# Router replicas made by 32 transposes, two copies moved, and stores issued by ScalarE

### What does this kernel compute?

```python
h = gelu(cond_128 @ W0 + b0); h = gelu(h @ W1 + b1)          # 128 samples
att = softmax(h @ W2 + b2)                                    # 8 shares a sample
agg_w = einsum('bk,koi->boi', att, weight); agg_b = att @ bias_k
flat = einsum('boi,bih->boh', agg_w, x) + agg_b               # x: 128 x 64 x 1024
scores = softmax(flat @ router.T + router_bias)               # 64 experts a token
top, idx = top_k(scores, 8); w_sum = top.sum()
out = x + flat * w_sum + dense(top, idx) @ expert_bias
```

### What does the change do?

The router's replicas are no longer copied by 16 small DMAs. GpSimd writes the router's rows four times over into half of `xT_sb`, TensorE transposes 32 blocks of it into PSUM, and ScalarE copies the result to `rT4` in two instructions. VectorE's first turns of group 1 come after the first softmax, and ScalarE copies z of group 1 before it evicts the third output pair, not after. Each eviction on ScalarE is followed by a wait for it and by the issue of its store on ScalarE's own queue; SyncE's queue keeps the loads and the two half stores behind VectorE.

```diff
@@ -75,7 +75,7 @@
         aT_all = sb("aT_all", [P, NJ, C])
         row_terms = sb("row_terms", [P, 2 * NE + NJ])
         r_sum, rb_all, ab_all = row_terms[:, 0:NE], row_terms[:, NE:2 * NE], row_terms[:, 2 * NE:]
-        rT4 = sb("rT4", [P, NQ, HC, NE])
+        rT4 = sb("rT4", [P, HB, NE])
         ident = sb("ident", [P, P])
         ident_pair = sb("ident_pair", [P, C])
         r_total = sb("r_total", [NE, 1])
@@ -90,6 +90,7 @@
         cond_sb, condT_sb, w0_sb, w1_sb, h1T_sb, h2T_sb, wide = [out_sb[:, 0, P * n:P * n + P] for n in range(7)]
         att_wide = wide.rearrange("b (q k s) -> b q k s", q=NQ, k=K)
         router_sb = out_sb[0:NE, 1, :]
+        router_rows = xT_sb[0:NE, 1].rearrange("e c t r -> e (c t r)").rearrange("e (b q r) -> e b q r", b=HB, q=NQ)
         rT_sb = out_sb[:, 2, 0:HC * NE].rearrange("p (c e) -> p c e", c=HC)
         att_diag = out_sb[:, 2, HC * NE:].rearrange("p (a s j) -> p a s j", a=PAIR, s=OS)
         w_rows = out_sb[:, 3, 0:GS * C].rearrange("p (f i) -> p f i", f=GS)
@@ -202,11 +204,6 @@
                 sp.dma_start(experts_sb[C * p:C * p + C, :], expert_bias).then_inc(experts_loaded, 16)
             for j in range(GT + HG, 2 * GT):
                 load_x(j)
-            sp.wait_ge(rT_kept, 1)
-            for b in range(NQ):
-                for q in range(NQ):
-                    sp.dma_start(rT4[Q * q:Q * q + Q, b].rearrange("p c e -> p (c e)"),
-                                 rT_sb[Q * b:Q * b + Q].rearrange("p c e -> p (c e)")).then_inc(rT4_loaded, 16)
             for j in range(2 * GT, SLOTS - GT):
                 load_x(j)
             for b in range(2):
@@ -214,19 +211,12 @@
                 for j in range(SLOTS - GT + HG * b, SLOTS - GT + HG * (b + 1)):
                     load_x(j)
-            for j in range(NJ):
-                sp.wait_ge(out_kept, j + 1)
-                if j < NJ - PAIR:
-                    sp.dma_start(out_tiles[j], out_sb[:, j % OT, :]).then_inc(stored[j % OT], 16)
-                else:
-                    sp.dma_start(out_tiles[j][:, 0:BANK], out_sb[:, j % OT, 0:BANK]).then_inc(stored[j % OT], 16)
-                    sp.wait_ge(last_kept, j - NJ + PAIR + 1)
-                    sp.dma_start(out_tiles[j][:, BANK:H], out_sb[:, j % OT, BANK:H]).then_inc(stored[j % OT], 16)
-                if j % PAIR == PAIR - 1:
-                    for k in range(j - PAIR + 1, j + 1):
-                        if k + SLOTS < NJ:
-                            sp.wait_ge(out_done, k + 1)
-                            load_x(k + SLOTS)
+            for k in range(NJ - SLOTS):
+                sp.wait_ge(out_done, k + 1)
+                load_x(k + SLOTS)
+            for j in range(NJ - PAIR, NJ):
+                sp.wait_ge(last_kept, j - NJ + PAIR + 1)
+                sp.dma_start(out_tiles[j][:, BANK:H], out_sb[:, j % OT, BANK:H]).then_inc(stored[j % OT], 16)
             for k in range(OT):
                 sp.wait_ge(stored[k], 16 * (NJ // OT) + (16 if k >= OT - PAIR else 0))
@@ -237,6 +227,8 @@
             pool.affine_select(out=ident[:], in_=ident[:], compare_op=ALU.not_equal, fill=1.0, base=0,
                                pattern=[[-1, P]], channel_multiplier=1).then_inc(consts_set, 1)
             pool.memset(ones[:], 1.0).then_inc(consts_set, 1)
+            pool.wait_ge(router_loaded, 16)
+            pool.tensor_copy(router_rows, router_sb.rearrange("e (b r) -> e b r", r=Q).unsqueeze(2).to_broadcast([NE, HB, NQ, Q])).then_inc(rows_set, 1)
             pool.wait_ge(small_kept, 1)
             for u, (start, n) in enumerate(UNITS):
@@ -301,15 +293,20 @@
                 act.wait_ge(out_bias_ready, unit_of(j) + 1)
                 if j >= OT:
                     act.wait_ge(stored[j % OT], 16 * (j // OT))
-                if j == 2:
-                    act.wait_ge(rT4_loaded, 16 * NQ * NQ)
                 act.wait_ge(out_done, j + 1)
                 nc.scalar.activation(out_sb[:, j % OT, cols], out_bank(j)[:, cols], ACT.Identity, bias=out_bias[:, j % KEEP:j % KEEP + 1],
                                      scale=w_sum[:, j % KEEP:j % KEEP + 1]).then_inc(out_kept, 1)
+                act.wait_ge(out_kept, j + 1)
+                act.dma_start(out_tiles[j][:, cols], out_sb[:, j % OT, cols]).then_inc(stored[j % OT], 16)
             def keep_pair(g, pair):
                 keep_out(FIRST[g] + 2 * pair)
                 keep_out(FIRST[g] + 2 * pair + 1)
+
+            def keep_rT4(half):
+                act.wait_ge(rT4_done, half + 1)
+                nc.scalar.activation(rT4[:, HB // 2 * half:HB // 2 * (half + 1)],
+                                     p_ps[:, 2 * BANK * half:2 * BANK * (half + 1)].rearrange("p (b e) -> p b e", e=NE), ACT.Copy).then_inc(rT4_kept, 1)
             def keep_mats(tiles, first, h, done, kept):
                 act.wait_ge(done, 1)
@@ -354,13 +351,15 @@
             keep_first_zp(1)
             keep_first_sT(0)
             keep_first_z(1)
+            keep_rT4(0)
+            keep_rT4(1)
             keep_pair(0, 0)
             exponentials(1)
             keep_pair(0, 1)
             keep_first_sT(1)
             keep_zp(1)
+            keep_z(1)
             keep_pair(0, 2)
-            keep_z(1)
             keep_pair(0, 3)
             exponentials(2)
             keep_zp(2)
@@ -446,12 +445,8 @@
             dve.wait_ge(dve_consts, 2)
             nc.vector.tensor_tensor(att_diag, attT_ps.rearrange("r (j a) -> r a j", a=PAIR).unsqueeze(2).to_broadcast([P, PAIR, OS, NJ]),
                                     own_slice[:].unsqueeze(1).unsqueeze(3).to_broadcast([P, PAIR, OS, NJ]), ALU.mult).then_inc(diag_ready, 1)
-            for j in range(1, 5):
+            for j in range(1, GT - 1):
                 keep_first(j)
-            turn_pair(1, 0, 0)
-            turn_pair(1, 1, 0)
-            keep_first(5)
-            keep_first(6)
             dve.wait_ge(early_kept, 2 * HH)
             dve.wait_ge(small_kept, 1)
@@ -518,12 +513,13 @@
             begin(0)
             softmax(0)
+            turn_pair(1, 0, 0)
             turn_pair(1, 0, 1)
+            begin(1)
             turn_pair(1, 0, 2)
-            begin(1)
             turn_pair(1, 0, 3)
-            for pair in range(1, GT // 2):
-                turn_pair(1, 1, pair)
+            dve.wait_ge(rT4_done, 2)
+            turn(1, 1)
             softmax(1)
             turn(2, 0)
             turn(2, 1)
@@ -546,8 +542,7 @@
                 pe.wait_ge(xT_ready[half], g)
                 if half == 0:
                     if g == 1:
-                        pe.wait_ge(rT4_loaded, 16 * NQ * NQ)
-                        pe.wait_ge(zp_kept, 2)
+                        pe.wait_ge(rT4_kept, 2)
                     else:
                         pe.wait_ge(z_kept, g + 1)
                         pe.wait_ge(logits_kept, g + 1)
@@ -558,7 +553,7 @@
                         for s in range(2):
                             block_of_h = HB // 2 * half + 2 * m + s
                             last = nc.tensor.matmul(p_ps[NE * s:NE * s + NE, BANK * q:BANK * q + Q * GT],
-                                                    rT4[Q * q:Q * q + Q, block_of_h % NQ, block_of_h // NQ, :],
+                                                    rT4[Q * q:Q * q + Q, block_of_h, :],
                                                     xT_sb[Q * q:Q * q + Q, half, 2 * m + s].rearrange("p t r -> p (t r)"),
                                                     start=(half == 0 and m == 0), stop=(half == 1 and m == HB // 4 - 1),
                                                     tile_position=(Q * q, NE * s))
@@ -588,6 +583,11 @@
                         last = nc.tensor.matmul(into[rows, NE * t:NE * t + NE], aT_all[rows, start + t, :],
                                                 z_sb[rows, (start + t) % GT, :], start=True, stop=True)
                 last.then_inc(logits_done, 1)
+
+            def make_rT4(half):
+                for b in range(HB // 2 * half, HB // 2 * (half + 1)):
+                    last = nc.tensor.transpose(p_ps[:, NE * b:NE * b + NE], router_rows[:, b].rearrange("e q r -> e (q r)"), ident[0:NE, 0:NE])
+                last.then_inc(rT4_done, 1)
             def turn_first(j):
                 pe.wait_ge(x_loaded[j], 16)
@@ -722,7 +722,12 @@
             pe.wait_ge(late_kept, HH)
             make_first_sT(0)
             make_first_z(1)
+            for half in range(2):
+                pe.wait_ge(first_kept[half], GT)
+            pe.wait_ge(rows_set, 1)
+            make_rT4(0)
             make_logits(1)
+            make_rT4(1)
             pe.wait_ge(experts_loaded, 16 * PAIR)
             out_pair(0, 0)
             make_half(1, 0)
```

More of the change, by code:

```diff
@@ L128, in adaln_ffn_kernel @@
         rT_done, rT_kept = sem("rT_done"), sem("rT_kept")
-        rT4_loaded = sem("rT4_loaded")
+        rows_set = sem("rows_set")
+        rT4_done, rT4_kept = sem("rT4_done"), sem("rT4_kept")
         r_total_ready = sem("r_total_ready")
```

### What did one profiled run look like?

The page is one execution under the profiler, slowest core; times in us unless marked ns, Lnnn a source line. Parts: engine busy times, 40 slices in busy tenths (PEclk is TensorE's granted clock), DMA queues, the critical chain, the costliest instruction groups (busy, mean ns, idle before and its releaser), DMA issues.

```text
span 235.9 us, 7993 instructions
## 1 busy us (share of the span) xinstructions
PE 219.0 (93%) x3482; PEld 123.1 (52%) x3482; DVE 147.9 (63%) x440; ACT 117.8 (50%) x130; POOL 30.8 (13%) x32
## 2 busy tenths in 40 slices
PE   4999888997969999999999978999999999999992
PEld 2986755451667455546554625545644665444330
DVE  2545899963599859398828894588627880590002
ACT  2547554335405444654357413654357427667672
POOL 1001212002400400024002400042002402000000
PEclk9999999999997999999999999999999999999999
DMA  5999999999970499799989997499985244476777
GB/s 171 354 412 313 332 252 361 407 412 422 406 284 3 170 367 341 289 329 368 375 295 329 358 341 277 195 346 332 407 288 216 115 181 176 188 285 252 306 289 295
DMA packets 20578, 69.79 MB, mean 296 GB/s; under 512 B 2686, under 2 KB 3200, under 8 KB 20544
## 3 DMA queue, kind: packets, MB, share of 16 engines
q1 hardware_dynamic: 20248, 69.22, 79.3%
q10 hardware_dynamic: 296, 0.07, 0.2%
HBM read 34.68 MB, written 33.55 MB: 289 GB/s over the span
## 4 chain that ended last, share of the span: by engine, by line
PE 82%; DMA 4%; SPq 4%; issue 3%; DVE 3%; ACT 2%; POOL 1%; DVEq 0%; ACTq 0%
PE out_ps L661 37%; PE p_ps L560 22%; PE p_ps L661 5%; DMA x_sb<-in_x_dram 4%; PE out_ps L663 4%; PE p_ps L571 3%; PE p_ps L588 3%; PE p_ps L577 3%; SPq L188 2%; PE p_ps L609 2%; DVE xT_sb L410 1%; ACT out_sb L307 1%; PE out_ps L577 1%; PE out_ps L665 1%; SPq L196 1%
## 5 line engine op out<-in xcount | busy, mean ns | idle before, releaser
L661 PE MATMUL out_ps<-x_sb,aT_own 64*64 64x512 f32 x228 | 106.1, 594 | 0.6 <-ACT out_sb L307 0.6
L667 PE MATMUL out_ps<-x_sb,aT_own 64*64 64x512 f32 x228 | 105.9, 595 | 0.0
L307 ACT ACTIVATE out_sb<-out_ps,out_bias,w_sum 128x1024 f32<-128x1024 f32 (+1 forms) x57 | 65.8, 1193 | 54.9 <-PE out_ps L667 54.8
L663 PE MATMUL out_ps<-experts_sb,sT_sb 64*64 64x512 f32 x192 | 89.3, 598 | 1.4 <-issue 1.4
L665 PE MATMUL out_ps<-experts_sb,sT_sb 64*64 64x512 f32 x192 | 89.3, 598 | 0.0
L410 DVE STREAM_TRANSPOSE xT_sb<-x_sb 128x1024 f32<-128x1024 f32 x56 | 65.3, 1215 | 29.0 <-DMA x_sb<-in_x_dram 28.7
L560 PE MATMUL p_ps<-xT_sb,rT 32*64 32x256 f32 x1792 | 53.3, 378 | 4.0 <-issue 4.0
L661 PEld LDWEIGHTS out_ps<-x_sb,aT_own 64*64 64x64 f32 x228 | 27.4, 133 | 53.8 <-issue 40.9
L560 PEld LDWEIGHTS p_ps<-xT_sb,rT 32*64 32x64 f32 x1792 | 41.5, 131 | 19.8 <-issue 15.0
L667 PEld LDWEIGHTS out_ps<-x_sb,aT_own 64*64 64x64 f32 x228 | 27.6, 133 | 0.0
L663 PEld LDWEIGHTS out_ps<-experts_sb,sT_sb 64*64 64x64 f32 x192 | 22.9, 132 | 3.7 <-issue 3.7
(11 more groups left out here) (107 smaller groups left out, 277.8 us busy)
## 6 DMA issues: line engine op xcount, KB each, us to landing
x_sb<-in_x_dram SPq DMA_DIRECT2D x64, 512.0 KB, 7.6
out_dram<-out_sb SPq DMA_DIRECT2D x62, 512.0 KB, 4.2
rT<-out_sb SPq DMA_DIRECT2D x16, 64.0 KB, 12.2
out_dram<-out_sb SPq DMA_DIRECT2D x4, 256.0 KB, 2.5
experts_sb<-n_L_ffn_expert_bias_dram SPq DMA_DIRECT2D x2, 256.0 KB
out_sb<-L_ffn_router_weight_dram SPq DMA_DIRECT2D x1, 256.0 KB, 3.6
out_sb<-in_L_cond_weight_dram SPq DMA_DIRECT2D x4, 32.0 KB
out_sb<-in_cond_dram SPq DMA_DIRECT2D x1, 64.0 KB, 1.8
```

The lines of the kernel that those rows point to most:

```text
L307: nc.scalar.activation(out_sb[:, j % OT, cols], out_bank(j)[:, cols], ACT.Identity, bias=out_bias[:, j % KEEP:j % KEEP + 1], scale=w_sum[: ...
L661: nc.tensor.matmul(into[low, to_a], aT_own[low, own, :], x_sb[low, s, to_a], start=first, stop=last)
L663: nc.tensor.matmul(into[low, to_b], sT[high, own_high, low], experts_sb[high, to_b], start=first, stop=last)
L667: done = nc.tensor.matmul(into[high, to_b], aT_own[high, own, :], x_sb[high, s, to_b], start=first, stop=last)
```

### What were the times without the change?

| | |
|---|---|
| time, median of 2 | 234.48 us |
| the profiled execution's own time | 237.64 us |
| its span | 235.9 us |
| TensorE busy | 219.0 us (93%) |
| VectorE, ScalarE, GpSimd busy | 147.9, 117.8, 30.8 us |
| moved by DMA | 69.79 MB, mean 296 GB/s |
| chain that ended last | TensorE 82%, DMA 4%, SyncE's queue 4% |

### What did the forecast say?

The prediction took TensorE to bound the kernel (busy 219.0 of 235.9 us). Start-up +1.5 and moved copy -1.3 were said to cancel, as were stores +2 and DMA relief -2: 234.2 us, range 230.5 to 238.5.

### Did it help?

Run time went up by 1.4%.

The changed kernel takes 240.08 us (median of 11 runs, 236.57 to 240.68) beside 236.04 us for the kernel before (10 runs, 233.92 to 240.23): a ratio of 1.0136, 95% interval 1.0073 to 1.0199, so about 3.2 us slower. The forecast was 234.2 us, in 230.5 to 238.5.

What follows compares the result with a forecast made beforehand.

Steps and rivals of the forecast that it cites:

- Start-up: Before group 1's first projection: 4 us of transposes, less 0.6 in an existing wait, 1.0 and 0.7 returned: about +1.5 us.
- The moved copy of z: Group 1: z's eviction, put ahead of two output evictions, finishes early; TensorE waits for those alone: about -1.3 us.
- ScalarE's issue: Before the logits of four steady groups: 0.9 us delay from two tiles passes 0.4 us slack by 0.5 us: +2 us.
- Loads freed from the stores and a quieter DMA: Loads no longer queue behind stores, small copies gone, TensorE's stalls fall in busy DMA stretches: about -2 us, least certain.
- the part about the small copies: Within the -2 us term: the DMA system is relieved of the sixteen small copies; no separate size given.
- The way to the other side: Issues block ScalarE far longer than 0.45 us while DMA is full, evictions hold up TensorE in every group: 240 us.

### Why was the prediction wrong?

The prediction said 234.2 us, no change that matters; the kernel is 1.36% slower (1.0073 to 1.0199). Its four terms (+1.5, -1.3, +2 and -2 us) add to +0.2 us, so to 234.7 and not 234.2 us, and the parts of the first to 1.7; neither slip decides anything.

The main cause: the stores. With the stores put back on SyncE's queue and all the rest of the change kept, the kernel takes 231.19 us, 1.1% less than before (ratio 0.9888); moving the stores to ScalarE gives that away and more, up to a ratio of 1.0136, and 1.0219 when the whole change was measured again. On the chip of that second measurement the loss splits into about 4.1 us for the gaps that the issues leave on ScalarE and about 3.8 us for the second queue.

**Start-up, forecast +1.5 us: wrong in size and sign.** It priced 32 transposes at 4 us from eight that took 1.11 us. Those eight start 0.107 us apart, the new ones 0.062 us, and sixteen took 1.21 us, so the term was 2.42 us; why the eight are slower is not shown. The first projection of group 1 did not come 1.5 us later: counted from ScalarE's first copy of a projection in group 0, it comes after 16.3 us in all six profiles with the transposes and after 16.64 us in the kernel before, 0.35 us earlier. (Up to that first copy the same program took 20.93 to 22.17 us from profile to profile, so the plain starts do not tell.)

**The moved copy of z, forecast -1.3 us: right.** With the stores put back TensorE no longer waits for GpSimd before the first logits of a full group, where it stood for 1.07 us, and these start 7.29 us after the eviction of the first projection begins (49.04 to 56.33), beside 8.57 before (50.27 to 58.84): 1.28 us.

**ScalarE's issue, forecast at 0.45 us a tile and +2 us in all: right mechanism, its place too narrow, its size half of the truth.** An issue takes 0.34 us, and the gap after an eviction is 0.47 to 0.49 us. The prediction counted it in one place only, ahead of the copy of z in four groups. The gap also separates the two evictions of every pair, which TensorE's next pair waits for: with the issues moved behind the copy of z, the wait of 0.43 us before the logits went, the waits for evictions rose from 2.0 to 4.2 us, and the time did not fall (241.85 us). With both evictions of each pair dispatched ahead of the issues, the time fell from 240.5 to 236.4 us on one chip: 4.1 us. A charge of the same size on ScalarE, with all stores on SyncE, cost about 5 us (231.19 to 236.54; 3.5 us in the profiles).

**Loads freed from the stores and a quieter DMA, forecast -2 us: the step that failed worst, in the part that the second queue has in it.** The term expected TensorE's unexplained stalls, idle time for which the profile shows no wait, to shrink. After the first projection of group 1 those over 0.2 us come to 4.4 us in the profile of the kernel before, and to 0.94 us and none in the two profiles with the transposes and one queue, so the part about the small copies may hold (single profiles; no run took only the copies away). The second queue brought the stalls back: 3.0 to 4.6 us in the four profiles with the transposes and two queues, the longest of each 2.5 to 3.0 us. With two queues and no gap on ScalarE the kernel still takes 236.4 us, a ratio of 1.0049 to the kernel before, where with one queue it is 0.9888; the 1.6 points, about 3.8 us, are the price of the second queue, with what the issues still take of ScalarE's time (each ratio to the kernel before on its own chip, and each known to 0.6 points). Of the difference between the two profiles 3.64 us lie in the stretch that holds the longest stall.

What TensorE waits for in a stall is shown by the traces, though by no experiment. The eight traces have 18 stalls of over 0.2 us after that projection, after 851, 979, 2116, 2243, 2495, 2748 or 3129 matmuls: places that lie 126 to 128 matmuls or a multiple of that apart, the same in every kernel. In each of the 18, TensorE goes on 1.2 to 1.6 us after a 16 KB packet of the instruction queue has ended (in the changed kernel it stood until 69.70 us, and the packet ended at 68.30). Between any two neighbours of the 20 such places from 851 to 3256 (those without a stall set in at the same distance), just one such packet ends, in all eight traces, and at none of the 160 places did TensorE start sooner than 1.2 us after it. The Trainium skill ("Runtime: NRT & Kernel Launch", Instruction fetch mechanics) says that an engine's instructions are refilled in blocks of 16 KB by DMAs on a queue of their own, mostly hidden. The packet's size agrees, and so does "mostly": at 142 of the 160 places TensorE did not stand for over 0.2 us; at the others it stood for up to 3.03 us.

Why the packet comes late stays open. Ahead of the stall after 979 matmuls it starts 3.9 to 4.4 us after the matmul that follows the 851st, in the four profiles with the transposes and two queues, and 1.2 to 1.3 us after it in the two with one queue. That it is held up because it shares the DMA with a second full queue is a reading that fits, and two profiles speak against a simple rule: without the transposes the packet started after 3.4 us with one queue and after 2.5 us with two, and all stalls came to 4.4 us with one queue and 1.7 us with two. No run kept the DMA clear of data at this place. The price of the second queue does not hang on that.

**The way to the other side** that the prediction named, issues that block ScalarE far longer while the DMA is full, did not come: over 64 issues of the changed kernel the longest took 0.377 us (with the issues moved behind the copy of z a single one took 1.52 us). The kernel got slower by many short gaps and a few stalls of TensorE.

### What carries over to other kernels?

A store behind its own eviction on the same engine costs the engine not the issue but the standstill around it, here 0.47 to 0.49 us per tile at an engine that is half idle; dispatch the next work first and issue the store behind that, and most of it goes (240.5 to 236.4 us). Where evictions come in pairs that free the buffers of the bottleneck engine, look at every place where two of them follow each other, not at the one with the least slack. Test the parts of a change apart: here one part won 1.1% and the other lost it and more. And add up idle time of one kind over the whole trace before you compare two kernels by one place: the stall in the second projection grew from 1.94 to 3.03 us, while all such stalls together went from 4.4 to 3.0 us.

### What did the hardware show that was not expected?

- TensorE's stalls are tied to positions in its program, 126 to 128 matmuls or a multiple of that apart, whatever the time is: one came after 979 matmuls in seven of the eight profiles, between 64.7 and 71.6 us, and each of the 18 over 0.2 us ended 1.2 to 1.6 us after a 16 KB packet of the instruction queue.
- A transpose of a 64 x 128 block into 128 x 64 costs 0.076 us in a run of sixteen (1.21 us) and 0.14 us in the run of eight at the start (1.11 us); the starts lie 0.062 and 0.107 us apart.
- ScalarE's issues run beside its copies: with an eviction dispatched first, an issue starts at 97.64 while a copy runs from 97.63.
